# The last cross attention of four batches: two flows of 16 units joined to one of 32

**Profile.** The page is one execution under the profiler, slowest core; times in us unless marked ns, Lnnn a source line. Parts: engine busy times, 40 slices in busy tenths (PEclk is TensorE's granted clock), DMA queues, the critical chain, the costliest instruction groups (busy, mean ns, idle before and its releaser), DMA issues. The chain is left out here.

```text
span 4666.2 us, 67864 instructions
## 1 busy us (share of the span) xinstructions
PE 3586.1 (77%) x25068; PEld 2540.1 (54%) x25068; DVE 2757.8 (59%) x6781; ACT 2154.6 (46%) x4170; POOL 1093.2 (23%) x705
## 2 busy tenths in 40 slices
PE   4776777899577678789857776789977767688996
PEld 3444545677345445577634544567754454366774
DVE  3885552466787654346678665435667855543665
ACT  2764442333485544233457454324436745432442
POOL 1544340000253433000035253200004524410000
PEclk9998998899698899789979898879988989897997
DMA  6540002010353001100145200200005510020001
GB/s 203 70 80 11 11 19 96 4 33 30 44 65 67 18 11 48 61 11 25 30 64 69 47 15 11 108 1 18 18 30 74 70 35 15 11 108 1 18 18 31
DMA packets 108133, 198.80 MB, mean 43 GB/s; under 512 B 9442, under 2 KB 84108, under 8 KB 105868
## 3 DMA queue, kind: packets, MB, share of 16 engines
q1 hardware_dynamic: 107788, 194.25, 18.6%
HBM read 141.23 MB, written 0.52 MB: 30 GB/s over the span
## 5 line engine op out<-in xcount | busy, mean ns | idle before, releaser
L211 POOL TENSOR_TENSOR stat<-stat,weights 128x2 f32<-128x2 f32 (+1 forms) x60 | 38.6, 643 | 2318.7 <-DVE stat L201 2186.9
L733 DVE TENSOR_SCALAR_CACHE_REDUCE arena<-scores_banks 128x1024 f32<-128x1024 f32 (+1 forms) x512 | 486.4, 987 | 40.5 <-PE scores_banks L544 39.8
L701 POOL TENSOR_TENSOR arena<-arena 128x1601 f32<-128x1601 f32 x120 | 431.8, 3598 | 322.1 <-DVE arena L746 322.1
L644 ACT ACTIVATE arena<-arena,small 128x1601 f32<-128x1601 f32 x256 | 418.9, 1636 | 135.7 <-DVE small L736 132.3
L1787 POOL TENSOR_TENSOR row_numbers<-row_numbers,weights 128x8 f32<-128x8 f32 (+1 forms) x224 | 368.1, 1645 | 387.1 <-DVE row_numbers L1832 384.5
L272 PE MATMUL scores_banks<-ctx_cols,arena 128*128 128x512 f32 (+3 forms) x1088 | 417.0, 535 | 37.7 <-PEq L2090 21.8
L298 PE MATMUL bank_d<-arena,ctx_rows 128*128 128x128 f32 (+3 forms) x3536 | 423.0, 277 | 4.3 <-DVE arena L2180 4.3
L298 PEld LDWEIGHTS bank_d<-arena,ctx_rows 128*128 128x128 f32 (+1 forms) x3536 | 405.3, 192 | 5.8 <-DVE arena L2180 5.8
L544 PE MATMUL scores_banks<-arena,weights 128*128 128x512 bf16 (+1 forms) x1024 | 262.6, 348 | 108.0 <-DVE arena L733 72.3
L272 PEld LDWEIGHTS scores_banks<-ctx_cols,arena 128*128 128x128 f32 (+1 forms) x1088 | 198.3, 194 | 255.9 <-issue 237.4
L1831 DVE TENSOR_REDUCE row_numbers<-weights 128x8 f32<-128x512 f32 (+1 forms) x224 | 152.7, 682 | 222.7 <-ACT weights L1714 209.6
(11 more groups left out here) (425 smaller groups left out, 7862.0 us busy)
## 6 DMA issues: line engine op xcount, KB each, us to landing
arena<-weights SPq DMA_DIRECT2D x256, 150.1 KB, 4.5
weights<-in_weights SPq DMA_DIRECT2D x8, 4096.0 KB, 12.9
ctx_cols<-in_ctxT SPq DMA_DIRECT2D x34, 800.5 KB, 7.4
ctx_rows<-in_ctx SPq DMA_DIRECT2D x34, 768.0 KB
arena<-weights SPq DMA_DIRECT2D x128, 100.1 KB, 4.6
arena<-in_experts SPq DMA_DIRECT2D x4, 3072.0 KB, 10.1
weights<-in_weights SPq DMA_DIRECT2D x1, 11791.0 KB, 43.0
arena<-in_ctxT SPq DMA_DIRECT2D x8, 800.5 KB
```

Source lines behind the costliest of these rows:

```text
L644: act.activation(buf(u, s), buf(u, s), ACT.Exp, bias=negmax_col(u, s), accum_out=first_total(u) if s == 0 else second_total(u)).then_inc(p ...
L701: pool.tensor_tensor(buf(u, 0), buf(u, 0), buf(u, 1), ALU.add).then_inc(weights.sem, 1)
L733: dve.tensor_scalar(buf(u, s)[:, a:e], M.psS[:, a:e], 1.0, None, ALU.mult, ALU.max, accum_out=max_col(u, s, p)).then_inc(used.sem, 1)
```

**Starting point.**

| what | us |
| --- | --- |
| median of three runs | 4670.45 |
| the profiled execution | 4667.6, span 4666.2 |
| TensorE / VectorE / ScalarE busy | 77% / 59% / 46% of the span |
| last round, first pair: first bn_stats to the add into x (L195 to L407) | 4323.5 to 4460.0 |
| last round, second pair | 4460.4 to 4595.8 |
| the flow's repeating part, granted TensorE clock | 1.00 |
| the same at the stage's beginning (4322 to 4345) | 0.85 |
| last round, first pair: score products of the first unit / of the second | 2.98 / 4.63 |

**Computes.**

```python
def _L3_xattn_ref(input_Q, input_K, input_V, attn_mask, flag, W_Q, W_K, W_V, W_O):
    B, S, D_MODEL, N_HEADS, D_K, D_V = (2, 256, 128, 16, 64, 64)
    Q = (input_Q @ W_Q)...   # 16 heads of 64
    K = (input_K @ W_K)...
    V = (input_V @ W_V)...
    scores = jnp.einsum('bhqd,bhkd->bhqk', Q, K) / np.sqrt(D_K)
    scores = jnp.where(attn_mask[:, None, :, :], jnp.float32(-1000000000.0), scores)
    attn = jax.nn.softmax(scores, axis=-1)
    context = jnp.einsum('bhqk,bhkd->bhqd', attn, V)
    return context... @ W_O
x = x + _L3_xattn_ref(_layernorm(x, axis=-1), ctx_1024, ctx_1024, mask_BxSxS2_bk1, 0, ...)
```

**Modification.** One call handles both pairs of a round: one `fold_queries` for both, one flow of 32 units, one `project_out` for both. In `fold_queries` the heads go in groups of four to one PSUM bank each, and ScalarE copies each group when it is done; the other caller of the helper, `cross2`, gets this form too, with one head. The first pair's two masks are spread in that block as before; the second pair's masks are spread on VectorE within the flow, at units 4 and 6. The second pair's queries, results and masks lie in a weight area that is free there.

```diff
@@ -234,7 +234,7 @@
 BOTH = (0, 1)
 
 
-def attend(nc, M, *, units, parts, keys, values, bufs, pt, consume, bias=None, keep=None, scale=1.0, first=None, load=None):
+def attend(nc, M, *, units, parts, keys, values, bufs, pt, consume, bias=None, keep=None, scale=1.0, first=None, load=None, beside=None):
 
 
     tiles = CTX_TILES
@@ -356,6 +356,8 @@
             for u in range(units + 2):
                 if 1 <= u <= units:
                     weight(u - 1)
+                if beside is not None and u < units:
+                    beside(dve, u)
                 if u < units:
                     maximum(u)
                 if u >= 2:
@@ -2082,11 +2084,13 @@
 assert A2_CTX + 2 * (S + NT * P) <= ARENA
 
 
-def fold_queries(nc, M, ks, weights, heads, qp, load=None, spread=None):
+def fold_queries(nc, M, weights, heads, qp, load=None, spread=None):
+
 
     done = M.count("fold_queries")
-    N = len(ks) * P
-    norm = LayerNorm(M, ks)
+    norm = LayerNorm(M, BOTH)
+    banks = [[M.psS[:, 512 * i:512 * (i + 1)] for i in range(4)], [M.psB, M.psC, M.psD, M.psA]]
+    groups = range(0, heads, 4)
     with nc.Block(no_gpsimd_drain=True) as block:
         if load is not None:
             @block.sync
@@ -2106,19 +2110,23 @@
         @block.tensor
         def _(pe):
             norm.on_tensor(pe)
-            for h in range(heads):
-                mm = pe.matmul(M.psS[:, h * N:(h + 1) * N], weights[:, h * P:(h + 1) * P],
-                               M.xnT[:, ks[0] * P:ks[0] * P + N], start=True, stop=True)
-            mm.then_inc(done.sem, 1)
+            for k in BOTH:
+                for i, g in enumerate(groups):
+                    for h in range(g, min(g + 4, heads)):
+                        mm = pe.matmul(banks[k][i][:, (h - g) * P:(h - g + 1) * P], weights[:, h * P:(h + 1) * P], M.XNT(k),
+                                       start=True, stop=True)
+                    mm.then_inc(done.sem, 1)
 
         @block.scalar
         def _(act):
             norm.on_scalar(act)
-            act.wait_ge(done.sem, done.at(1))
-
-            act.activation(qp.rearrange("p (b h t) -> p h b t", h=heads, t=T),
-                           M.psS[:, 0:heads * N].rearrange("p (h b t) -> p h b t", h=heads, t=T), ACT.Copy)
-    done.passed(1)
+            for k in BOTH:
+                for i, g in enumerate(groups):
+                    m = min(4, heads - g)
+                    act.wait_ge(done.sem, done.at(len(groups) * k + i + 1))
+                    act.activation(qp[k].rearrange("p (b h t) -> p h b t", h=heads, t=T)[:, g:g + m],
+                                   banks[k][i][:, 0:m * P].rearrange("p (h b t) -> p h b t", h=m, t=T), ACT.Copy)
+    done.passed(2 * len(groups))
     norm.end()
 
 
@@ -2132,7 +2140,7 @@
 def cross2(nc, M):
 
     qp, UT = M.at(A3_Q, 2 * P), M.at(A3_UT, 2 * P)
-    fold_queries(nc, M, BOTH, M.w("x2_qk"), 1, qp)
+    fold_queries(nc, M, M.w("x2_qk"), 1, [qp[:, k * P:(k + 1) * P] for k in BOTH])
     cols2, rows2 = second_context(M)
     cols, rows = M.ctxT + cols2, M.ctxN + rows2
     second = M.count("second_context")
@@ -2152,37 +2160,51 @@
     project_out(nc, M, BOTH, lambda k: [(UT[:, k * P:(k + 1) * P], M.w("x2_wv"))])
 
 
-def cross3(nc, M, k, batch_masked, load_ctx):
-
-    qp = M.at(A3_Q, H * P)
-    UT = M.at(A3_UT, H * P).rearrange("p (h t) -> p h t", t=P)
+def cross3(nc, M, batch_masked, load_ctx):
+
+
+    qp = [M.at(A3_Q, H * P), M.away(0, 0, H * P)]
+    UT = [a.rearrange("p (h t) -> p h t", t=P) for a in (M.at(A3_UT, H * P), M.away(0, H * P, H * P))]
     loaded = [M.count(f"x3_mask{b}_loaded") for b in range(2)]
-    keep, gone = ([M.at(A3_MASKS + (2 * i + b) * S, S) for b in range(2)] for i in range(2))
-    masked = [M.at(A3_MASKED + b * ((S + 3) // 4), (S + 3) // 4).bitcast(U8)[:, 0:S] for b in range(2)]
+    keep = [M.at(A3_MASKS + b * S, S) for b in range(2)] + [M.away(1, b * S, S) for b in range(2)]
+    gone = [M.at(A3_MASKS + (2 + b) * S, S) for b in range(2)] + [M.away(1, (2 + b) * S, S) for b in range(2)]
+    n = (S + 3) // 4
+    masked = [a.bitcast(U8)[:, 0:S] for a in [M.at(A3_MASKED + b * n, n) for b in range(2)] +
+              [M.away(1, 4 * S + b * n, n) for b in range(2)]]
+    spread = M.count("x3_masks_spread")
 
     def load_masks(sp):
+        for b in range(4):
+            for h in range(2):
+                sp.dma_start(masked[b][h * T:(h + 1) * T], batch_masked(b)).then_inc(loaded[b // 2].sem, 16)
+
+    def spread_mask(dve, b):
+        dve.tensor_scalar(keep[b], masked[b], -1.0, 1.0, ALU.mult, ALU.add).then_inc(spread.sem, 1)
+        dve.tensor_scalar(gone[b], masked[b], -8e9, None, ALU.mult).then_inc(spread.sem, 1)
+
+    def spread_first(dve):
+        dve.wait_ge(loaded[0].sem, loaded[0].at(64))
         for b in range(2):
-            for h in range(2):
-                sp.dma_start(masked[b][h * T:(h + 1) * T], batch_masked(b)).then_inc(loaded[b].sem, 16)
-
-    def spread_masks(dve):
-
-        for b in range(2):
-            dve.wait_ge(loaded[b].sem, loaded[b].at(32))
-            dve.tensor_scalar(keep[b], masked[b], -1.0, 1.0, ALU.mult, ALU.add)
-            dve.tensor_scalar(gone[b], masked[b], -8e9, None, ALU.mult)
-    fold_queries(nc, M, (k,), M.w("x3_qk"), H, qp, load=load_masks, spread=spread_masks)
-    for c in loaded:
-        c.passed(32)
+            spread_mask(dve, b)
+
+    fold_queries(nc, M, M.w("x3_qk"), H, qp, load=load_masks, spread=spread_first)
+
+    def beside(dve, u):
+
+        if u in (4, 6):
+            dve.wait_ge(loaded[1].sem, loaded[1].at(64))
+            spread_mask(dve, 2 + (u - 4) // 2)
+        if u % 8 == 0:
+            dve.wait_ge(spread.sem, spread.at(2 * (u // 8 + 1)))
 
     def keep_rows(dve, link, u):
-        b, p = u // 8, u % 8
-        return dve.tensor_copy(UT[:, 2 * p:2 * p + 2, b * T:(b + 1) * T],
+        b, p = (u // 8) % 2, u % 8
+        return dve.tensor_copy(UT[u // 16][:, 2 * p:2 * p + 2, b * T:(b + 1) * T],
                                M.psD[:, 0:P].rearrange("p (h t) -> p h t", t=T))
 
     def first(pe, u, what):
-        if u % 8 == 0:
-            c = (M.cols if what == "cols" else M.rows)[u // 8]
+        if u in (16, 24):
+            c = (M.cols if what == "cols" else M.rows)[u // 8 - 2]
             pe.wait_ge(c.sem, c.at(0))
 
     def load(sp, scores, weighed):
@@ -2192,13 +2214,15 @@
             sp.wait_ge(weighed.sem, weighed.at(8 * (b + 1)))
             load_ctx(sp, b, "rows")
 
-    attend(nc, M, units=16, parts=lambda u: [(slice(0, P), qp[:, u * P:(u + 1) * P], u // 8)],
-           keys=lambda b, a, m: M.ctxT[b][:, a:a + m], values=lambda b, j: M.ctxN[b][0:CTX_TILES[j][1], j, :],
+    attend(nc, M, units=32, parts=lambda u: [(slice(0, P), qp[u // 16][:, (u % 16) * P:(u % 16 + 1) * P], u // 8)],
+           keys=lambda b, a, m: M.ctxT[b % 2][:, a:a + m], values=lambda b, j: M.ctxN[b % 2][0:CTX_TILES[j][1], j, :],
            bufs=[M.at(a, 1664) for a in A3_BUF], pt=M.at(A3_PT, 1664), consume=keep_rows,
-           bias=lambda u: gone[u // 8], keep=lambda u: keep[u // 8], scale=0.125,
-           first=first if k == 1 else None, load=load if k == 0 else None)
+           bias=lambda u: gone[u // 8], keep=lambda u: keep[u // 8], scale=0.125, first=first, load=load, beside=beside)
+    for c in loaded:
+        c.passed(64)
+    spread.passed(8)
     vo = M.w("x3_vo")
-    project_out(nc, M, (k,), lambda _: [(UT[:, h, :], vo[:, P * h:P * (h + 1)]) for h in range(H)])
+    project_out(nc, M, BOTH, lambda k: [(UT[k][:, h, :], vo[:, P * h:P * (h + 1)]) for h in range(H)])
 
 
 def quantised(nc, M):
@@ -2451,10 +2475,6 @@
             return lambda i: cross1(nc, M, k, lambda b: A["seen"][bass.ds(4 * i + 2 * k + b, 1)], A["weights"],
                                     lambda sp, b: reload_rows(sp, i, 1 - k, b))
 
-        def cross3_of(k):
-            return lambda i: cross3(nc, M, k, lambda b: A["masked"][bass.ds(4 * i + 2 * k + b, 1)].rearrange("o t s -> (o t) s"),
-                                    lambda sp, b, what: reload_ctx(sp, i, b, what))
-
         layers = [
             cross0_of(0), cross0_of(1),
             lambda i: self_attention(nc, M, "a0", rope="0", biased=False, causal=False, scale=1.0,
@@ -2469,7 +2489,8 @@
             lambda i: self_attention(nc, M, "a2", rope="1", biased=True, causal=True, scale=1.0 / math.sqrt(HD)),
             lambda i: experts(nc, M, "m2", E=8, kind="gelu", up=wide("m2_up"), up3=None, down=wide("m2_down"),
                             router=M.w("m2_router"), loaded="experts2_loaded", b1=M.w("m2_b1"), b2=M.w("m2_b2", 8), by_batch=True),
-            cross3_of(0), cross3_of(1),
+            lambda i: cross3(nc, M, lambda b: A["masked"][bass.ds(4 * i + b, 1)].rearrange("o t s -> (o t) s"),
+                             lambda sp, b, what: reload_ctx(sp, i, b, what)),
             lambda i: self_attention_top(nc, M, "a3", scale=1.0 / math.sqrt(HD), top=32,
```

(2 more changed lines are left out.)

**Outcome.** The edit saved 1.5% of the run time.

The kernel after takes 4596.6 us (median of four runs, 4593.8 to 4606.9) beside 4670.4 us for the kernel before: ratio 0.9846, 95% interval 0.9826 to 0.9866.

A forecast was written before the change was run, and what follows sets the result against it. The prediction took TensorE to bound the repeating flow at 7.15 us a unit. About 13.5 us saved a round, less 1 for masks and 0.3 for the other caller, gave net 12, 48 in four: 4622 us, range 4607 to 4641.

The forecast's parts named there:

- The main cause: Last cross attention: joining two TensorE-bound flows saves one filling and draining and most of one start, about 13.5 us a round.
- the prediction's terms for this stage alone: Last cross attention: about 13.5 us a round saved by start, flow and output, against 1 us for masks in the flow.
- 0.3 us for the other caller's second product and copy: In cross2, the helper's other caller: the new form of the queries' block was to cost 0.3 us a round.
- the forecast range: Whole kernel: 4607 to 4641 us around the predicted 4622 us.
- The masks in the flow: Second pair's four mask operations, 1.0 us each, on VectorE in two units: at most 0.5 us delay each, 1 us a round.
- the start: Joined stage, first statistics to first scores: 14 to 15 us instead of 20.4 for two separate starts.
- The rival: Long joined flow loses the clock: eight units a round at 11.1 us, 32 us lost against 12, about 4750 us; slower 0.03.

**Why the prediction was right on the joined stage and wrong on the whole.**

**The main cause was forecast.** Two flows of 16 units lay end to end, each bound by TensorE at 7.15 us a unit with a start, a filling and a draining of its own; joining them takes one set away. The last cross attention went from 272.8 to 259.7 us in the last round, 52.3 us of the 71.2 by which the two profiled spans differ, where the prediction's terms for this stage alone gave 12.5 us a round, 50 us in all. With both pairs' queries made together but the flows left apart the stage took 270.1 us: 2.6 us of a round belong to the joined queries (net of the second pair's masks, which that kernel also spreads in the flow), 10.4 to the uninterrupted flow and its one output block.

**The step that failed: "0.3 us for the other caller's second product and copy".** The helper that makes the queries has a second caller, the third layer's cross attention, and the prediction priced its new form as 1.2 us lost in four rounds. This stage and the self attention behind it became 20.1 us shorter (283.3 to 263.2 us over four rounds): 21.3 of the 25.4 us by which the 4622 us forecast missed the measured 4596.6. The second product and copy lengthened nothing: the first copy ran under the second product, and the first scores began 0.10 us earlier. In the last round TensorE's granted clock, which is at 0.50 (1.2 GHz) when these scores begin, rose less than 3 us behind the first of them instead of 6, so the first 16 score products took 6.03 us instead of 7.63; the clock's later falls and rises moved with it. In three of four rounds the self attention was granted the full clock once more, and its part from the bias' add on took 15.7 to 15.8 us instead of 19.5.

That this comes from the queries' block, not from the joined stage, three changes show. With the old block put back in that stage alone the kernel took 4619.0 us, against 4596.6 and 4603.3 in two sets of runs of the kernel after; that is inside the forecast range and 3 us from the 4622 us forecast, though only one of its four profiled rounds was slow in the same way as the kernel before. With the scores put 0.34 us later by two idle copies it took 4623.5 us, and every round was as slow there as the kernel before is in three of four (71.6 us for this stage and the self attention behind it). With the new block alone in the kernel before it took 4661.8 us against 4672.1 (ratio 0.9985, 0.9971 to 0.9998). In 24 of the 32 rounds that were profiled the stage ahead had the same length within 0.2 us; there the stage with the new block was short in 10 rounds of 12 and with the old one in none of four. It is not the moment of the clock's fall that sets the two apart: where it fell 2.18 us behind the stage's beginning, the 16 score products took 7.65 us with the old block and 6.03 with the new.

**Why so little moves so much.** A product of no use, put into TensorE's gap before the scores, made the kernel before faster, 4663.6 us against 4673.6, with the scores no earlier: the gap ahead of them shrank from 0.92 to 0.59 us, and the first 16 score products took 5.86 us in the last round instead of 7.63. So it is the work in the gap after the clock fell that counted, and an earlier start of the scores only as far as it shortens the gap. The Trainium skill, TensorE: Matmul & The Clock Gate, Part 1, says that hardware sets TensorE's clock to one of two rates by how busy the engine has lately been; the added product agrees.

**What was mis-sized.** The masks in the flow were given 1 us a round because VectorE has room in a unit of 7.15 us. They were placed at units 4 and 6, where units still follow one another at 6.83 us, set by the chain of VectorE and ScalarE (in such a unit VectorE waits 1.59 us for the exponential and ScalarE 0.71 us for VectorE): the two units took 8.96 and 8.64 us, TensorE waited for VectorE, and the first 15 units took 108.3 us instead of 105.5. Some of that is the lower clock at the flow's beginning: in the one profiled round of the joined flow without that fall (old block put back, first round) they took 107.5. Against this the start was better than forecast, 13.0 us and not 14 to 15: behind the last product one copy of four heads is left, 0.60 us for 1.88 us, and the second pair's normalisation adds 0.8 us. The output product also follows the flow's last one sooner: TensorE stands idle 0.72 us between them, and 1.79 us before, where the context's transfers were still being issued at the first flow's end (at the second flow's end, with none to issue, it was 0.72 there too). These errors nearly cancel: that the stage's 13.1 us a round came so close to the 12.5 is in part luck.

**The rival.** The prediction's way to a slower kernel was a clock that falls in the long flow. It did not: it fell once in the filling (granted clock 0.92 from 4279 to 4300 us), and from 4300 us to the flow's end at 4517 every window shows 1.00. The opposite was shown: in the kernel with the queries made together and the flows apart the clock fell between the flows (0.69 in that window), and the 32 output products took 5.43 us in place of 3.81.

**Still open.** What decides the second rise in the self attention is not settled: with the new block it came in each of the ten rounds just named, with the added product in one of four, although the third layer's cross attention was short in all of these. The traces of these fourteen rounds give a hint that no run tested: it came where the clock had fallen 2.10 to 2.25 us behind the stage's beginning, and not in the three rounds of the added product where it had fallen at 2.04 to 2.09. Why a round meets the clock at one moment or another is open too; it shifts further stages, and repeated runs of the kernel before, or of the kernel after, lie 11 to 21 us apart.

**What to carry to other kernels.**

Where two pipelined flows of the same limit stand end to end, price one filling, one draining and one start; that sum held within 1 us a round here. The clock can fall between them too, which cost 1.6 us in the output product of the kernel with the flows apart. When a helper changes form, look at every caller, and where TensorE is at the lower clock ask how long its gap before the next dense work is: tenths of a microsecond there were worth 1.6 us in the scores and 3.8 us in the next stage. Work moved into a flow can be free only where another engine is the limit, and the first units here were not such a place; later units were not tried.

**What was not expected of the hardware.**

One 128-column product of 0.63 us, whose result is not used, made a kernel of 4673.6 us 10 us faster (ratio 0.9977, 0.9967 to 0.9987): TensorE's clock rose earlier in the scores behind it, and the first 16 of them took 5.86 us for 7.63. A delay of 0.34 us in the same place, four times in a run, made the kernel after about 20 to 27 us slower (4623.5 against 4603.3 and 4596.6).
